# Score maxima ahead of the low-order queries, scores in rounds over three key groups in other PSUM banks, and idle matmuls on a constant operand

## Chip, cores and metric

One Trainium2 chip, one kernel launched on 8 cores at once, no communication between them. Each core computes 256 of the 2,048 rows. The metric is the device time of the slowest core, in microseconds (us).

## The reference, cut to what matters

```python
x = x + xattn(layernorm(x), ctx, ctx, Wq, bq, Wk, bk, Wv, bv, Wo, bo)   # 16 heads, 8 wide, 32 keys
x = x + ffn(layernorm(x), We, be, Wg, bg)            # 8 experts, top 2
x = x + compress(ctx, layernorm(x), conv_w, conv_b)  # memory shift with a strided convolution
x = x + moe(layernorm(x), w_router, w1, w2, w3)      # 8 experts, top 2, hidden width 176

def xattn(q, k, v, ...):
    Q, K, V = heads(q @ Wq + bq), heads(k @ Wk + bk), heads(v @ Wv + bv)
    attn = softmax(einsum('bhqd,bhkd->bhqk', Q, K) / sqrt(8))
    return merge(einsum('bhqk,bhkd->bhqd', attn, V)) @ Wo + bo
```

x is 4 x 512 x 128 and ctx 4 x 32 x 128, all float32. The change touches only the attention layer and the idle matmuls at the start.

## The kernel before

The kernel is written by hand, engine by engine. Each engine (SyncE for DMAs, GpSimd, ScalarE, VectorE, TensorE) has its own list of instructions, which it runs strictly in that order; semaphores tie the lists together. A core's 256 rows are two tiles of 128, HEAD (0) and TAIL (1), always taken in `ORDER = (TAIL, HEAD)`.

The start. VectorE zeroes `idle_operand` (L538), and TensorE, which waits for that (L724), runs `keep_clock(bank[5], WAKE)`: 15 matmuls of 256 columns whose result is read by nobody, only to keep the engine running. Meanwhile x arrives, VectorE and GpSimd make its layernorm (xn, L476), TensorE transposes TAIL (L730), does one more idle matmul, computes the keys (L734), transposes HEAD (L730), does two more idle matmuls (`STAY`, L735), and then the queries of TAIL and HEAD (L738), two passes each. ScalarE copies the transposed rows (x1T, L384) and turns the queries into their high-order part q_hi (L388).

Precision. Matmuls of scores run on a reduced-precision float type in parts: a high part and the rest, the low part. A score is K_hi q_hi + K_hi q_lo + K_lo q_hi. VectorE makes K_all_hi (L566), KT_lo (L571) and q_lo (L575); GpSimd makes K_all_lo (L327).

The softmax. TensorE multiplies q_hi by K_all_hi for all heads and keys with the queries on the partitions (`maxima`, L741, 512 columns). VectorE takes from that, for each query and head, the negated maximum over the keys (negmax, L580). TensorE transposes negmax (L768), ScalarE copies it (negmaxT, L392). The scores proper are computed the other way round, keys on the partitions, in four key groups c = 0 to 3 of four heads each, one PSUM bank for each (`ps_scores`). A group takes three matmuls of 256 columns for the parts, and one that adds the negated maximum (`less_maxima`, L764). ScalarE takes the exponential of each group (probsT, L395), and TensorE multiplies by the values: 16 small matmuls (`values`, L791), two for each group and tile. V_aug (L583) holds the values; a column of ones in it yields the denominators. VectorE divides (L596, L598), TensorE transposes (L807) and applies Wo (L814), after it has laid x plus bias in the bank (L810). TensorE's list has the HEAD transposition (L807) ahead of the TAIL output (L814).

In the kernel before, VectorE makes q_lo ahead of negmax. TensorE has the values' projection (L748, L750) between the two maxima, and then takes the high and low parts of the groups in this order, with the transposed maxima set in between:

```python
            pe.wait_ge(q_lo, TILES)
            high_key_scores(0)      # K_hi q_hi and K_hi q_lo
            transposed_maxima(TAIL)
            high_key_scores(1)
            pe.wait_ge(KT_lo, 1)
            high_key_scores(2)
            pe.wait_ge(K_all_lo, 1)
            low_key_scores(0)       # K_lo q_hi
            transposed_maxima(HEAD)
            low_key_scores(1); low_key_scores(2)
            pe.wait_ge(V_ready, 1)
            high_key_scores(3); low_key_scores(3)
            pe.wait_ge(maxT_ready, TILES)   # then less_maxima of all four
```

Of the kernel before, what the change touches and what calls it, by code (L numbers as in the profile page):

```python
# [14 lines left out]
def block_program(nc, x_rows, qk_pack, bias_rows, vo_pack, ffn0_pack, be, conv_pack, ctx_rows, w13_pack, w2_pack, out):  # L15
    f32 = mybir.dt.float32
    f32r = mybir.dt.float32r
    ALU = mybir.AluOpType
    ACT = mybir.ActivationFunctionType
    AX = mybir.AxisListType  # L20
# [5 lines left out]
    P = 128  # L26
    D = 128
    TILES = x_rows.shape[1] // D
    S = TILES * P
    H = 16  # L30
# [2 lines left out]
    NKEY = 2 * ctx_rows.shape[0]  # L33
    NC4 = H * NKEY // P
    H4 = H // NC4
    WAKE, STAY = 15, 2
    E = be.shape[0]
    EH = w2_pack.shape[1]
    NCH = EH // P
# [10 lines left out]
    HEAD, TAIL = 0, 1  # L50

    ORDER = (TAIL, HEAD)
# [22 lines left out]
    hi, lo = 0, 1  # L75
# [4 lines left out]
    with es:  # L80
        def sb(name, shape, dt=f32):
            return es.enter_context(nc.sbuf_tensor(name, shape, dt))

        def sem(name):
            return es.enter_context(nc.semaphore(name))

        def flat(v):
            names = " ".join("abcd"[:len(v.shape) - 1])
            return v.rearrange(f"p {names} -> p ({names})")
# [11 lines left out]
        head_mask = sb("head_mask", [P, H])  # L101
        key_head_mask = sb("key_head_mask", [P, H4])

        idle_operand = sb("idle_operand", [P, S], f32r)
        minus_half = sb("minus_half", [P, TILES])
        scratch = sb("scratch", [P, 2])

# [26 lines left out]
        K_all = [sb(f"K_all_{s}", [P, H, NKEY], f32r) for s in ("hi", "lo")]  # L134
        V_aug = sb("V_aug", [P, NC4, H4, VW])
        x1T = sb("x1T", [P, S])
        q_p = [sb(f"q_{s}", [P, S], f32r) for s in ("hi", "lo")]
        negmax = sb("negmax", [P, TILES, H])
# [49 lines left out]
        bank = [pair[i - i % 2][:, i % 2, :] for i in range(6)]  # L188
        bank += [es.enter_context(nc.psum_tensor(f"bank{i}", [P, 512], f32)) for i in (6, 7)]
        ps_keys, ps_values = bank[0], bank[1]  # L190
        ps_x1T, ps_q, ps_max = {HEAD: bank[2], TAIL: bank[3]}, {HEAD: bank[6], TAIL: bank[7]}, {HEAD: bank[4], TAIL: bank[5]}
        ps_scores = [bank[6], bank[7], bank[0], bank[1]]
        ps_maxT = {HEAD: bank[2], TAIL: bank[3]}
        ps_pv, ps_aT, ps_o = {HEAD: bank[2], TAIL: bank[3]}, {HEAD: bank[6], TAIL: bank[7]}, {HEAD: bank[4], TAIL: bank[5]}
        ps_xT = {HEAD: bank[0], TAIL: bank[1]}
        ps_bg = bank[3]
        ps_logits = [bank[2], bank[4]]
# [12 lines left out]
        rows_zeroed, pads_zeroed, seed_ready, ident_ready, head_rows_ready, ones_ready, masks_ready, places_ready = (  # L210
            sem(s) for s in ("rows_zeroed", "pads_zeroed", "seed_ready", "ident_ready", "head_rows_ready", "ones_ready", "masks_ready",
                             "places_ready"))

        idle_ready, eps_ready = sem("idle_ready"), sem("eps_ready")
        w1_first_hi, x_bo_ready = sem("w1_first_hi"), sem("x_bo_ready")
        negmaxT_zeroed, gateT_zeroed, convZ_zeroed = sem("negmaxT_zeroed"), sem("gateT_zeroed"), sem("convZ_zeroed")

        k_psum, KT_hi, KT_lo, K_all_hi, K_all_lo, v_psum, V_ready = (sem(s) for s in (
            "k_psum", "KT_hi_s", "KT_lo_s", "K_all_hi_s", "K_all_lo_s", "v_psum", "V_ready"))
        x1T_psum, x1T_ready, q_psum, q_hi, q_lo, max_psum, negmax_ready, e_psum, probs_ready, pv_psum, attn_ready = (  # L220
            sem(s) for s in ("x1T_psum", "x1T_ready", "q_psum", "q_hi_s", "q_lo_s", "max_psum", "negmax_ready", "e_psum",
                             "probs_ready", "pv_psum", "attn_ready"))
        maxT_psum, maxT_ready, aT_psum, aT_ready, o_psum = (sem(s) for s in (
            "maxT_psum", "maxT_ready", "aT_psum", "aT_ready", "o_psum"))
# [28 lines left out]
        def turn(t):  # L253

            return ORDER.index(t) + 1

        def cols(t):
            return slice(P * t, P * t + P)
# [186 lines left out]
        def _(dve):  # L445
# [89 lines left out]
                                  ).then_inc(gate_ready[k], 1)  # L535


            dve.memset(idle_operand[:, :].bitcast(f32), 0.0).then_inc(idle_ready, 1)  # L538
            dve.memset(scratch[:, :], 0.0).then_inc(seed_ready, 1)
            dve.memset(rows[:, :], 0.0).then_inc(rows_zeroed, 1)  # L540
            dve.memset(bn[:, :, :, STATS:STATS + 2], 0.0).then_inc(eps_ready, 1)
# [19 lines left out]
            for t in ORDER:  # L561
# [9 lines left out]
            dve.scalar_tensor_tensor(KT_p[lo][:, :], ps_keys[:, 0:NKEY], bk_col, KT_p[hi][:, :].bitcast(f32), ALU.add,  # L571
                                     ALU.subtract).then_inc(KT_lo, 1)
            for t in ORDER:
                dve.wait_ge(q_hi, turn(t))
                dve.scalar_tensor_tensor(q_p[lo][:, cols(t)], ps_q[t][:, 0:P], bq_col, q_p[hi][:, cols(t)].bitcast(f32),  # L575
                                         ALU.add, ALU.subtract).then_inc(q_lo, 1)

            for t in ORDER:
                dve.wait_ge(max_psum, turn(t))
                dve.tensor_reduce(negmax[:, t, :], ps_max[t][:, :].rearrange("p (h k) -> p h k", h=H), AX.X, ALU.max,  # L580
                                  negate=True).then_inc(negmax_ready, 1)
            dve.wait_ge(v_psum, 1)
            dve.tensor_tensor(V_aug[:, :, :, 0:DK], ps_values[:, 0:D].rearrange("p (c h k) -> p c h k", c=NC4, h=H4),  # L583
                              key_head_mask[:, :].unsqueeze(1).unsqueeze(3).broadcast_to([P, NC4, H4, DK]), ALU.mult
# [122 lines left out]
        def _(pe):  # L707
# [9 lines left out]
            def keep_clock(free_bank, n):  # L717


                for _ in range(n):  # L720
                    pe.matmul(free_bank[:, 0:S], idle_operand[:, 0:P], idle_operand[:, :], start=True, stop=True)  # L721


            pe.wait_ge(idle_ready, 1)  # L724
            keep_clock(bank[5], WAKE)

            pe.wait_ge(ident_ready, 1)
            for t in ORDER:
                pe.wait_ge(xn_ready[0], turn(t))
                pe.transpose(ps_x1T[t][:, 0:P], xn[0][:, t, :], ident).then_inc(x1T_psum, 1)  # L730
                if turn(t) == 1:
                    keep_clock(bank[5], 1)
                    pe.wait_ge(ld_qk, 16)
                    pe.matmul(ps_keys[:, 0:NKEY], Wk, ctxT, start=True, stop=True).then_inc(k_psum, 1)  # L734
            keep_clock(bank[5], STAY)  # L735
            for t in ORDER:
                pe.wait_ge(x1T_ready, turn(t))
                pe.matmul(ps_q[t][:, 0:P], Wq, x1T[:, cols(t)], start=True, stop=True).then_inc(q_psum, 1)  # L738
            def maxima(t):
                pe.wait_ge(q_hi, turn(t))  # L740
                pe.matmul(ps_max[t][:, :], q_p[hi][:, cols(t)], flat(K_all[hi][:, :, :]), start=True, stop=True  # L741
                          ).then_inc(max_psum, 1)

            pe.wait_ge(K_all_hi, 1)
            maxima(TAIL)
            pe.wait_ge(ones_ready, 1)
            pe.wait_ge(ld_rows, 16)
            pe.matmul(ps_values[:, 0:D], ones[:, :], bv, start=True, stop=False)  # L748
            pe.wait_ge(ld_vo, 16)
            pe.matmul(ps_values[:, 0:D], ctxT_heads, Wv, start=False, stop=True).then_inc(v_psum, 1)  # L750
            maxima(HEAD)

            def group(w, c):
                return flat(w[:, H4 * c:H4 * c + H4, :])

            def high_key_scores(c):
                pe.matmul(ps_scores[c][:, 0:S], group(K_all[hi], c), q_p[hi][:, :], start=True, stop=False)
                pe.matmul(ps_scores[c][:, 0:S], group(K_all[hi], c), q_p[lo][:, :], start=False, stop=False)

            def low_key_scores(c):  # L760
                pe.matmul(ps_scores[c][:, 0:S], group(K_all[lo], c), q_p[hi][:, :], start=False, stop=False)

            def less_maxima(c):
                pe.matmul(ps_scores[c][:, 0:S], group(head_rows, c), negmaxT[:, :], start=False, stop=True).then_inc(e_psum, 1)  # L764

            def transposed_maxima(t):
                pe.wait_ge(negmax_ready, turn(t))
                pe.transpose(ps_maxT[t][0:H, 0:P], negmax[:, t, :], ident).then_inc(maxT_psum, 1)  # L768

            pe.wait_ge(q_lo, TILES)  # L770
            high_key_scores(0)
            transposed_maxima(TAIL)
            high_key_scores(1)
            pe.wait_ge(KT_lo, 1)
            high_key_scores(2)
            pe.wait_ge(K_all_lo, 1)
            low_key_scores(0)
            transposed_maxima(HEAD)
            low_key_scores(1)
            low_key_scores(2)  # L780
            pe.wait_ge(V_ready, 1)
            high_key_scores(3)
            low_key_scores(3)
            pe.wait_ge(head_rows_ready, 1)
            pe.wait_ge(maxT_ready, TILES)
            for c in range(NC4):
                less_maxima(c)

            def values(c, t):
                at = c * H4 * VW  # L790
                last = pe.matmul(ps_pv[t][:, at:at + H4 * VW], probsT[:, c, cols(t)], flat(V_aug[:, c, :, :]),  # L791
                                 start=True, stop=True)
                if c == NC4 - 1:
                    last.then_inc(pv_psum, 1)


            for c, t in [(0, TAIL), (0, HEAD)] + [(c, TAIL) for c in range(1, NC4)] + [(c, HEAD) for c in range(1, NC4)]:
                if t == TAIL:
                    pe.wait_ge(probs_ready, c + 1)
                values(c, t)  # L800


            pe.wait_ge(x_bo_ready, 1)
# [45 lines left out]
            for t in ORDER:  # L849
                pe.wait_ge(xT_lo[0], turn(t))  # L850
                last = pe.matmul(ps_logits[0][:, E * t:E * t + E], xT_p[0][lo][:, cols(t)], ffn0_p[hi][:, at],
                                 start=False, stop=(turn(t) == TILES))
# [180 lines left out]
```

## Time and profile before

| what | us |
|---|---|
| median of 3 runs (lowest, highest) | 45.28 (45.19, 45.53) |
| the profiled execution, whole | 45.09 |
| its span on the slowest core, core 4 | 43.3 |
| its span on the fastest cores, 3 and 5 | 42.6 |
| TensorE busy on core 4 | 38.3 (88%) |
| VectorE, GpSimd, ScalarE busy on core 4 | 28.9, 23.9, 19.5 |

The span runs from a core's first to its last instruction. The profiled execution took 1.8 us more than the span of its slowest core. Matmuls overlap one another, so the distance from one start to the next says what a matmul costs, and its own duration what the reader of its result waits.

### The profile page before, as it was taken

The numbers are of one execution on the slowest core, as the hardware profiler recorded it, in microseconds if no ns is written. First come the engines' busy times: TensorE is split into PE (matmuls) and PEld (weight loads), VectorE is DVE, ScalarE is ACT, GpSimd is POOL, SyncE is SP. The second block draws the span as 40 slices with busy tenths as digits, with TensorE's granted clock in tenths as the row PEclk, the third lists the DMA queues.
The fourth block names the chain that finished last, engine by engine and source line by source line (L and its number), as shares of the span: only waits on it lengthen the run. The fifth ranks groups of instructions, "written<-read, shape, count | busy, mean of one in ns | idle before, by whom it ended". The sixth has DMA issues, their size and how long they took to land.

```text
span 43.3 us, 802 instructions; the slowest of 8 cores (42.6 to 43.3 us)
## 1 busy us (share of the span) xinstructions
PE 38.3 (88%) x260; PEld 34.6 (80%) x260; DVE 28.9 (67%) x112; ACT 19.5 (45%) x52; POOL 23.9 (55%) x35
## 2 busy tenths in 40 slices
PE   0999997998999989999999999699999999999600
PEld 0999895896987959778998985499999999999200
DVE  2757486995073877999876697519549999994000
ACT  3950225045605547379960101604997999100300
POOL 5707205979992089629943245992393499910000
PEclk9999999999999999999999999999999999999999
DMA  0265989799998820000000000000000000000012
GB/s 0 74 199 30 290 300 261 203 270 312 291 340 306 292 91 15 0 8 0 0 0 0 0 0 0 0 8 0 0 0 0 15 0 0 0 0 0 0 44 77
DMA packets 1350, 3.71 MB, mean 86 GB/s; under 512 B 169, under 2 KB 578, under 8 KB 1346
## 3 DMA queue, kind: packets, MB, share of 16 engines
q1 hardware_dynamic: 1346, 3.66, 29.3%
q8 instruction: 2, 0.03, 0.3%
q14 instruction: 2, 0.02, 0.1%
HBM read 3.53 MB, written 0.13 MB: 84 GB/s over the span
## 4 chain that ended last, share of the span: by engine, by line
PE 78%; DVE 5%; ACT 4%; issue 3%; POOL 3%; POOLq 0%
PE banks L721 10%; PE banks L711 8%; PE banks L715 7%; PE banks L712 7%; PE bank L952 5%; PE banks L791 5%; PE banks L878 4%; POOL rstd L308 3%; PE bank L712 2%; PE bank L711 2%; PE bank L715 2%; PE banks L741 2%; PE banks L830 2%; DVE xc L469 1%; DVE bn L460 1%
## 5 line engine op out<-in xcount | busy, mean ns | idle before, releaser
L312 POOL TENSOR_TENSOR w_lo<-w_in,w_hi 128x384 fp32r<-128x384 f32 (+2 forms) x7 | 8.8, 1279 | 3.2 <-DVE gate_wide L533 1.6
L308 POOL TENSOR_TENSOR rstd<-mean_var,minus_half 128x1 f32<-128x1 f32 (+1 forms) x7 | 4.0, 569 | 6.1 <-DVE mean_var L465 6.1
L711 PE MATMUL banks<-x1T_hi,w_hi 128*128 128x256 f32 x22 | 6.4, 290 | 0.4 <-ACT x1T_hi L368 0.4
L721 PE MATMUL banks<-idle_operand 128*128 128x256 f32 x20 | 5.4, 428 | 1.2 <-DVE idle_operand L538 1.2
L715 PE MATMUL banks<-x1T_lo,w_hi 128*128 128x256 f32 x22 | 6.2, 281 | 0.0
L712 PE MATMUL banks<-x1T_hi,w_lo 128*128 128x256 f32 x22 | 6.1, 278 | 0.0
L721 PEld LDWEIGHTS banks<-idle_operand 128*128 128x128 f32 x20 | 4.5, 318 | 1.2 <-DVE idle_operand L538 1.2
L357 POOL TENSOR_TENSOR hidden_lo<-hidden,hidden_hi 128x512 fp32r<-128x512 f32 x3 | 3.9, 1296 | 1.4 <-ACT hidden_hi L435 1.3
L711 PEld LDWEIGHTS banks<-x1T_hi,w_hi 128*128 128x128 f32 x22 | 4.1, 188 | 0.6 <-ACT x1T_hi L368 0.6
L682 DVE TENSOR_TENSOR gated<-banks,silu_h 128x512 f32<-128x512 f32 (+1 forms) x6 | 3.8, 638 | 1.1 <-ACT silu_h L431 1.1
L715 PEld LDWEIGHTS banks<-x1T_lo,w_hi 128*128 128x128 f32 x22 | 4.1, 188 | 0.0
L712 PEld LDWEIGHTS banks<-x1T_hi,w_lo 128*128 128x128 f32 x22 | 4.1, 188 | 0.0
L689 DVE TENSOR_TENSOR hidden<-bank,gated 128x512 f32<-128x512 f32 (+1 forms) x6 | 3.9, 647 | 0.2
L431 ACT ACTIVATE silu_h<-banks 128x256 f32<-128x256 f32 x11 | 3.7, 384 | 0.5 <-PE banks L715 0.3
L363 ACT ACTIVATE w_hi<-w_in 128x640 fp32r<-128x640 f32 (+1 forms) x4 | 3.1, 779 | 0.0
L312 POOL TENSOR_TENSOR ffn_lo<-ffn_in,ffn_hi 128x512 fp32r<-128x512 f32 (+1 forms) x2 | 2.7, 1349 | 0.4 <-DVE ffn_hi L589 0.4
L952 PE MATMUL bank<-hidden,w_in 128*128 128x256 f32 x10 | 2.5, 379 | 0.0
L878 PE MATMUL banks<-weighted,diagonals 128*128 128x128 f32 x16 | 2.4, 284 | 0.0
L327 POOL TENSOR_TENSOR K_all_lo<-KT_lo,head_mask 128x512 fp32r<-128x512 f32 x1 | 1.0, 1047 | 2.3 <-DVE KT_lo L571 2.3
L460 DVE BATCH_NORM_STATS2 bn<-banks 128x6 f32<-128x128 f32 x4 | 1.2, 299 | 1.5 <-PE banks L899 0.7
L878 PEld LDWEIGHTS banks<-weighted,diagonals 128*128 128x128 f32 x16 | 2.1, 189 | 0.1
L791 PEld LDWEIGHTS banks<-V_aug,probsT 128*128 128x128 f32 x16 | 1.9, 191 | 0.3 <-ACT probsT L395 0.3
(187 smaller groups left out, 99.9 us busy)
## 6 DMA issues: line engine op xcount, KB each, us to landing
w_in<-w_pack SPq DMA_DIRECT2D x3, 704.0 KB, 9.5
ffn_in<-ffn_pack SPq DMA_DIRECT2D x1, 520.0 KB, 4.0
vo_in<-vo_pack SPq DMA_DIRECT2D x1, 256.0 KB, 2.7
conv_w<-conv_pack SPq DMA_DIRECT2D x1, 256.0 KB, 11.0
qk_in<-qk_pack SPq DMA_DIRECT2D x1, 160.0 KB, 2.3
x<-x_rows SPq DMA_DIRECT2D x1, 128.0 KB, 2.1
out<-yT SPq DMA_DIRECT2D x1, 128.0 KB, 1.7
rows<-bias_rows SPq DMA_DIRECT2D x1, 1.0 KB
```

The source lines that it names most:

```text
L308: pool.tensor_tensor(rstd[:, k, at], mean_var[:, k, at, 1], minus_half[:, at], ALU.pow).then_inc(rstd_ready[k], 1)
L312: pool.tensor_tensor(part[lo][:, at], whole[:, at], part[hi][:, at].bitcast(f32), ALU.subtract).then_inc(low_ready, 1)
L357: pool.tensor_tensor(hidden_p[lo][:, PAIRS[n], :], hidden[:, PAIRS[n], :], hidden_p[hi][:, PAIRS[n], :].bitcast(f32), ALU.subtract).then_i ...
L682: dve.tensor_tensor(gated[:, PAIRS[n], :], h_banks(PAIRS[n], 1), silu_h[:, PAIRS[n], :], ALU.mult).then_inc(gated_ready, 1)
L689: dve.tensor_tensor(hidden[:, PAIRS[n], :], ps_gate[:, 0:S].unsqueeze(1).broadcast_to([P, width, S]), gated[:, PAIRS[n], :], ALU.mult).the ...
L711: pe.matmul(o, lhs[hi], rhs[hi], start=start, stop=False)
L712: pe.matmul(o, lhs[lo], rhs[hi], start=False, stop=False)
L715: return pe.matmul(o, lhs[hi], rhs[lo], start=False, stop=stop)
L721: pe.matmul(free_bank[:, 0:S], idle_operand[:, 0:P], idle_operand[:, :], start=True, stop=True)
L791: last = pe.matmul(ps_pv[t][:, at:at + H4 * VW], probsT[:, c, cols(t)], flat(V_aug[:, c, :, :]), start=True, stop=True)
L878: last = pe.matmul(ps_mix[t][:, 0:D], ident, weighted[:, t, e - DVE_E, :], start=(e == DVE_E), stop=(e == E - 1))
L952: pe.matmul(ps_y[:, 0:S], w2_in[:, P * c:P * c + P], hidden[:, c, :], start=False, stop=(c == SECOND[-1])).then_inc(y_psum, 1)
```

## The change

Four edits. `idle_operand` is no longer a tensor in SBUF which VectorE zeroes, but a view of a constant 0.0 which the framework writes before the engines start; TensorE's wait for it goes, and its 15 idle matmuls can start at once. The two idle matmuls of `STAY` go. VectorE takes negmax of both tiles ahead of q_lo of both tiles. On TensorE the two maxima follow each other, ahead of the values' projection; the scores of groups 0, 1 and 2 run in rounds (high keys, low keys, low queries), with group 3 whole at the end; `values` runs tile by tile. The score groups, the transposed maxima, the values' products and the transposed attention use other banks.

```diff
-    WAKE, STAY = 15, 2
+    WAKE = 15
-        idle_operand = sb("idle_operand", [P, S], f32r)
+        idle_operand = nc.const_aps.tensor(0.0, [P, S], f32).bitcast(f32r)
-        ps_scores = [bank[6], bank[7], bank[0], bank[1]]
-        ps_maxT = {HEAD: bank[2], TAIL: bank[3]}
-        ps_pv, ps_aT, ps_o = {HEAD: bank[2], TAIL: bank[3]}, {HEAD: bank[6], TAIL: bank[7]}, {HEAD: bank[4], TAIL: bank[5]}
+        ps_scores = [bank[0], bank[2], bank[3], bank[7]]
+        ps_maxT = {HEAD: bank[4], TAIL: bank[5]}
+        ps_pv, ps_aT, ps_o = {HEAD: bank[6], TAIL: bank[1]}, {HEAD: bank[3], TAIL: bank[2]}, {HEAD: bank[4], TAIL: bank[5]}
-            dve.memset(idle_operand[:, :].bitcast(f32), 0.0).then_inc(idle_ready, 1)
             for t in ORDER:
+                dve.wait_ge(max_psum, turn(t))
+                dve.tensor_reduce(negmax[:, t, :], ...).then_inc(negmax_ready, 1)
+            for t in ORDER:
                 dve.wait_ge(q_hi, turn(t))
                 dve.scalar_tensor_tensor(q_p[lo][:, cols(t)], ...).then_inc(q_lo, 1)
-            for t in ORDER:
-                dve.wait_ge(max_psum, turn(t))
-                dve.tensor_reduce(negmax[:, t, :], ...).then_inc(negmax_ready, 1)
-            pe.wait_ge(idle_ready, 1)
             keep_clock(bank[5], WAKE)
-            keep_clock(bank[5], STAY)
             maxima(TAIL)
+            maxima(HEAD)
             # the four matmuls of the values' projection
-            maxima(HEAD)
+            pe.wait_ge(KT_lo, 1)
+            for c in range(NC4 - 1):
+                high_scores(c)          # K_hi q_hi
+            transposed_maxima(TAIL)
+            pe.wait_ge(K_all_lo, 1)
+            for c in range(NC4 - 1):
+                low_key_scores(c)       # K_lo q_hi
+            transposed_maxima(HEAD)
+            pe.wait_ge(q_lo, TILES)
+            pe.wait_ge(head_rows_ready, 1)
+            low_query_scores(0)         # K_hi q_lo
+            pe.wait_ge(maxT_ready, TILES)
+            less_maxima(0)
+            for c in range(1, NC4 - 1):
+                low_query_scores(c)
+                less_maxima(c)
+            high_scores(NC4 - 1)
+            low_key_scores(NC4 - 1)
+            low_query_scores(NC4 - 1)
+            less_maxima(NC4 - 1)
+            pe.wait_ge(V_ready, 1)
-            for c, t in [(0, TAIL), (0, HEAD)] + [(c, TAIL) for c in range(1, NC4)] + [(c, HEAD) for c in range(1, NC4)]:
-                if t == TAIL:
+            for t in ORDER:
+                for c in range(NC4):
                     pe.wait_ge(probs_ready, c + 1)
-                values(c, t)
+                    values(c, t)
```

## Rows read from the trace of the kernel before

**Rows 1.** The cores: span of each, then its mean granted TensorE clock

```profile
core 4: 43.3 us, clock 1.000
core 5: 42.6 us, clock 1.000
core 7: 43.2 us, clock 1.000
```

**Rows 2.** Chain that ended last, core 4: start, length, what

```profile
1.19 3.57 PE banks L721 x15
...
10.31 0.39 ACT probsT L395
...
10.75 1.98 PE banks L791 x16
```

**Rows 3.** Timeline, core 4, VectorE's first instruction: start, length, [idle before <- releaser]

```profile
0.86 0.27 DVE L538 MEMSET idle_operand<- 128x256 f32 x1 [0.86 <-PEq L1023]
```

**Rows 4.** Stretches of core 4: length, busy time of engines, then PEclk (granted clock)

```profile
1.00:2.00 1.00, 0.81 (x4) 0.81 (x4) 0.75 (x9) 1.00 (x1) 0.76 (x5) 1.00 0.19 44
8.00:9.00 1.00, 1.00 (x10) 0.88 (x9) 1.00 (x2) 0.13 (x1) 0.94 (x5) 1.00 0.80 248
```

**Rows 5.** Query matmuls' weight loads (shortest/median/longest ns), core 4, then core 5

```profile
L738 PEld LDWEIGHTS bank<-x1T,qk_in x4: 237/330/333, 5.9 to 6.5; 128*128 128x128 f32 x4
L738 PEld LDWEIGHTS bank<-x1T,qk_in x4: 186/189/189, 5.4 to 5.9; 128*128 128x128 f32 x4
```

**Rows 6.** Timeline of TensorE, core 4

```profile
4.65 0.44 PE L730 MATMUL banks<-diagonals,xn 128*128 128x128 f32 x1
6.06 0.85 PE L738 MATMUL bank<-x1T,qk_in 128*128 128x128 f32 x4
7.24 0.47 PE L741 MATMUL banks<-K_all_hi,q_hi 128*128 128x512 f32 x1 [0.32 <-ACT q_hi L388]
7.55 0.38 PE L748 MATMUL banks<-rows,ones 128*128 128x128 f32 x2
7.91 0.48 PE L741 MATMUL banks<-K_all_hi,q_hi 128*128 128x512 f32 x1
8.23 0.28 PE L757 MATMUL bank<-q_hi,K_all_hi 128*128 128x256 f32 x1
...
8.73 0.28 PE L758 MATMUL bank<-q_lo,K_all_hi 128*128 128x256 f32 x1
8.85 0.28 PE L757 MATMUL banks<-q_hi,K_all_hi 128*128 128x256 f32 x1
...
9.20 0.27 PE L768 MATMUL banks<-diagonals,negmax 128*16 128x128 f32 x1
9.92 0.48 PE L764 MATMUL bank<-negmaxT,head_rows 128*128 128x256 f32 x2
```

**Rows 7.** Timeline of ScalarE and VectorE, core 4

```profile
5.88 0.28 ACT L384 ACTIVATE x1T<-banks 128x128 f32<-128x128 f32 x1 [0.47 <-PE banks L730]
6.73 0.62 ACT L388 ACTIVATE q_hi<-bank,qk_in 128x128 fp32r<-128x128 f32 x2 [0.58 <-PE bank L738]
7.13 0.61 DVE L575 SCALAR_TENSOR_TENSOR q_lo<-bank,qk_in,q_hi 128x128 fp32r<-128x128 f32 x2 [0.32 <-ACT q_hi L388]
7.75 1.37 DVE L580 TENSOR_REDUCE negmax<-banks 128x16 f32<-128x512 f32 x2
```

**Rows 8.** Timeline of TensorE and ScalarE, core 5

```profile
6.42 0.47 PE L741 MATMUL banks<-K_all_hi,q_hi 128*128 128x512 f32 x1 [0.15 <-ACT q_hi L388]
9.13 0.48 PE L764 MATMUL bank<-negmaxT,head_rows 128*128 128x256 f32 x2
9.96 1.98 PE L791 MATMUL banks<-V_aug,probsT 128*128 128x36 f32 x16
5.91 0.76 ACT L388 ACTIVATE q_hi<-bank,qk_in 128x128 fp32r<-128x128 f32 x2 [0.18 <-PE bank L738]
```

**Rows 9.** Timeline of GpSimd, core 4: its first wait after the low parts of the weights

```profile
15.36 0.71 POOL L308 TENSOR_TENSOR rstd<-mean_var,minus_half 128x2 f32<-128x2 f32 x1 [2.08 <-DVE mean_var L465]
```

More of the change, by code:

```diff
@@ L212, in block_program @@
                              "places_ready"))
-        idle_ready, eps_ready = sem("idle_ready"), sem("eps_ready")
+        eps_ready = sem("eps_ready")
         w1_first_hi, x_bo_ready = sem("w1_first_hi"), sem("x_bo_ready")
@@ L573, in _ @@
             for t in ORDER:
+                dve.wait_ge(max_psum, turn(t))
+                dve.tensor_reduce(negmax[:, t, :], ps_max[t][:, :].rearrange("p (h k) -> p h k", h=H), AX.X, ALU.max,
+                                  negate=True).then_inc(negmax_ready, 1)
+            for t in ORDER:
                 dve.wait_ge(q_hi, turn(t))
@@ L576, in _ @@
                                          ALU.add, ALU.subtract).then_inc(q_lo, 1)
-            for t in ORDER:
-                dve.wait_ge(max_psum, turn(t))
-                dve.tensor_reduce(negmax[:, t, :], ps_max[t][:, :].rearrange("p (h k) -> p h k", h=H), AX.X, ALU.max,
-                                  negate=True).then_inc(negmax_ready, 1)
             dve.wait_ge(v_psum, 1)
@@ L750, in _, with high_scores, low_query_scores @@
             pe.matmul(ps_values[:, 0:D], ctxT_heads, Wv, start=False, stop=True).then_inc(v_psum, 1)
-            maxima(HEAD)
             def group(w, c):
                 return flat(w[:, H4 * c:H4 * c + H4, :])
-            def high_key_scores(c):
+            def high_scores(c):
                 pe.matmul(ps_scores[c][:, 0:S], group(K_all[hi], c), q_p[hi][:, :], start=True, stop=False)
-                pe.matmul(ps_scores[c][:, 0:S], group(K_all[hi], c), q_p[lo][:, :], start=False, stop=False)
             def low_key_scores(c):
                 pe.matmul(ps_scores[c][:, 0:S], group(K_all[lo], c), q_p[hi][:, :], start=False, stop=False)
+            def low_query_scores(c):
+                pe.matmul(ps_scores[c][:, 0:S], group(K_all[hi], c), q_p[lo][:, :], start=False, stop=False)
             def less_maxima(c):
@@ L768, in transposed_maxima @@
                 pe.transpose(ps_maxT[t][0:H, 0:P], negmax[:, t, :], ident).then_inc(maxT_psum, 1)
-            pe.wait_ge(q_lo, TILES)
[L771 to L780, printed above, removed]
-            pe.wait_ge(V_ready, 1)
[L782 to L787, printed above, removed]
+            pe.wait_ge(KT_lo, 1)
[6 more added lines that the diff above has]
+            transposed_maxima(HEAD)
+            pe.wait_ge(q_lo, TILES)
+            pe.wait_ge(head_rows_ready, 1)
[9 more added lines that the diff above has]
+            less_maxima(NC4 - 1)
+            pe.wait_ge(V_ready, 1)
             def values(c, t):
```

## Prediction

> **What bounds the kernel now.** I read the cores first [rows 1]: the metric is the slowest core, here core 4 at 43.3 us, and core 5, with the same program, needs 42.6. The reader should ask what the 0.7 us are. The chain of waits on core 4 [rows 2] begins with the 15 idle matmuls and stays almost wholly on TensorE through the attention: the scores, one exponential on ScalarE (10.31), the 16 small value matmuls (10.75). The granted-clock column reads 1.00 throughout [rows 4], the 2.4 GHz level, but the durations contradict it for the start: a 128x128 weight load of the queries took 330 ns at the median on core 4, 189 on core 5 [rows 5]. On core 4 TensorE was at the lower level, 1.2 GHz, until about 6.6 us, where the shortest of its four loads (237 ns) lies between the two kinds; core 5 had reached the upper one before its own queries. The idle matmuls ran at 3.57 / 15 = 0.24 us apiece before that [rows 2].
>
> What the late rise costs is read where both cores start the same instruction: `less_maxima(0)` at 9.92 on core 4 and at 9.13 on core 5 [rows 6, 8], 0.79 us apart, and the spans end 0.7 apart [rows 1]. So (a) what the attention stage loses reaches the end nearly whole, and (b) the time depends on which core gets its clock last.
>
> **The sum: what the head of the chain gives.** The idle matmuls start at 1.19 [rows 2] behind VectorE's memset, which starts at 0.86 and takes 0.27 [rows 3]. Started by the same release as that memset, they begin at 0.75 to 0.86; I take 0.8, so 0.4 us earlier. They end 0.4 earlier too, near 4.3. Nothing follows from that directly: the first transposition, at 4.65 [rows 6], waits for xn, which comes from x's DMA, VectorE and GpSimd.
>
> The two idle matmuls of `STAY` stand ahead of the TAIL queries. At the lower level they cost 2 x 0.21 us. The TAIL queries then start near 5.6 in place of 6.06 on core 4. The HEAD queries gain less, as x1T of HEAD is ready at 5.88 + 0.28 = 6.16 [rows 7] either way. With it they start near 6.3, and q_hi of HEAD ends near 7.27 where it ends now at 6.73 + 0.62 = 7.35: 0.08 gained. On core 5, at the upper level, both idle matmuls fit into the wait for x1T of HEAD, so q_hi of HEAD stays at 5.91 + 0.76 = 6.67 [rows 8]: nothing gained.
>
> **The sum: the reordered scores.** I follow the HEAD tile, as it sets the end: the TAIL output stands in TensorE's list behind the HEAD transposition, so an earlier TAIL waits for HEAD.
> - `maxima(HEAD)` now starts 0.14 after q_hi of HEAD, the distance of 7.24 on core 4 [rows 6] from the end of the TAIL q_hi, some 0.37 after 6.73 [rows 7]. Core 4: 7.41 (before 7.91). Core 5: 6.81 (before 7.09: it followed `maxima(TAIL)` at 6.42 [rows 8] by the 0.67 of rows 6, 7.91 - 7.24).
> - The values' projection is moved behind it: 7.55 - 7.24 = 0.31, then four matmuls of 0.11, which is 0.75 to the first score matmul in place of 8.23 - 7.91 = 0.32 [rows 6]. Core 4: 8.16 (before 8.23). Core 5: 7.56 (before 7.41, by the same 0.32).
> - From there six matmuls at 8.85 - 8.73 = 0.12 [rows 6] and one transposition at about 0.15 come before the HEAD maxima's transposition: 0.86. Core 4: 9.02 (before 9.20 [rows 6]). Core 5: 8.42 (before 8.41, by 0.72 back from 9.13). VectorE isn't late: negmax of both tiles takes 1.37 [rows 7], from about 7.3 on core 4 to 8.66.
> - From that transposition to `less_maxima(0)` it is 9.92 - 9.20 = 0.72, through ScalarE's copy [rows 6]. It stays. q_lo, 0.61 behind negmax, is ready near 9.3 on core 4, and `low_query_scores(0)` fits in before. So `less_maxima(0)` comes at 9.74 on core 4 (0.18 earlier) and 9.14 on core 5 (unchanged). TensorE has nothing to do for about half a microsecond here: in the kernel before, the low parts and group 3 filled this gap.
> - Behind it now stand the three `less_maxima`, two low-query matmuls and group 3's three: 9 x 0.118 = 1.06 to the first value matmul. Before it is 10.75 - 9.92 = 0.83 on core 4 and 9.96 - 9.13 = 0.83 on core 5, bound by the first exponential [rows 2, 6, 8]. The work moved out of the gap costs 0.23.
> - The value matmuls: TAIL's group 3 needs the last exponential, which by 0.26 to 0.28 for each follows closely; I find it just hidden. 0 to 0.05, and 0.02 off for the first one's wait. The HEAD products end with the last of 16 in both orders.
>
> Total at the end of the HEAD products, with the clock's rise where it was: core 4, -0.18 + 0.23 = +0.05; core 5, +0.01 + 0.22 = +0.2. The same 0.2 holds for core 7, 43.2 us [rows 1], whose queries ran at the upper level as well: 43.4.
>
> **The clock's rise.** With the idle matmuls 0.4 earlier I expect the rise up to 0.4 earlier on a core that is late. The price of a late rise: core 5 had it by about 4.1, core 4 at 6.6, for 0.79 us, 0.32 for each us. 0.4 x 0.32 = 0.13 off on the slowest cores. Bounds: 0 to 0.4 x 0.5, half of it, as an engine at half speed can lose no more.
>
> **Other edits.** VectorE loses a memset of 0.27 [rows 3] at a time when it then waits for x: nothing. The new banks: every bank is still read by someone before it is written anew, and the waits that guard it stand further back in the list; nothing, bounds 0 and +0.1 (one wait on an exponential, of which 0.39 is the duration [rows 2]). VectorE's casts of the first FFN's weights start up to 0.2 later on core 4, and GpSimd's low parts behind them; GpSimd waits 2.08 us for VectorE before its next urgent instruction [rows 9], which covers it; without that cover it would be the 0.2. Reading the idle operand from one repeated element: nothing in this trace shows such a matmul; bounds -0.1 to +1 (a quarter of the idle matmuls' 3.57 us), and I take 0, since idle matmuls read zeros in both cases and 0.3 us lie between their end and the transposition.
>
> **Forecast.** Slowest core: 43.3 to 43.4, less 0.13 = 43.2 to 43.3. With the 1.8 around it that is 45.1, against 45.09 profiled. The median of the runs shown lies 0.19 above that execution: **45.3 us**, range of this case 44.9 to 45.8. About 1% (0.45 us) is what a measurement of this kernel can tell from no change.
>
> **Rivals.**
> - *All rises early.* If 0.4 us of earlier work brings the last core's rise to where core 5 has it, all cores look like core 5 plus 0.2: 42.8 to 42.9, so 44.6 to 44.8 after 1.8, and 44.7 to 44.9 as a median. For it: the idle matmuls run unbroken longer before anything interrupts them. Against: the cores of one execution differ by 2.5 us in the rise though all start at 1.19, so something other than the start decides. Together with a HEAD tile that gains more than I find (the half microsecond of gap closing, if the HEAD transposition came by up to 0.36 earlier, when negmax is ready): 44.5. Chance 0.18.
> - *A rise lost, slower.* The engine is now less occupied in the stretch in which the late cores rise: 0.3 us of nothing between 4.3 and 4.65, then two idle matmuls fewer (0.43), then gaps before the queries of HEAD and before `maxima(HEAD)`. If on one of eight cores the rise at 6.6 doesn't come and it comes some 3 us later, that core pays 3 x 0.32 to 3 x 0.5 = 1 to 1.5 us: 46.3 to 46.8. It decides from a rise that is more than about 1.5 us later on any core. For it: the two matmuls removed are the ones next to the latest rise. Against: real work fills much of that stretch, and every core rose in the trace. The Trainium skill (TensorE: Matmul & The Clock Gate, "What's actually happening") says that the gate sets the clock by how busy TensorE has recently been, the rule that speaks against this change; that the late cores rose while matmuls followed one another agrees with it, but no row shows one that failed to rise. Chance 0.17.
> - *The rounds cost more than I find.* If group 3's exponential or the casts end last, another 0.3 to 0.4: 45.7 to 46.0, slower without the clock's help. For it: the 1.06 us behind `less_maxima(0)` are serial. Chance 0.13.
>
> **Chances.** The forecast's case has 0.52; its range lies within 1% but for its ends. Faster by over 1% 0.19, within 1% 0.53, slower by over 1% 0.28. The range for 8 in 10 takes in most of the fast rival, the third one and the lower edge of the lost rise: 44.7 to 46.3.
>
> **What would show it.** On the slowest core of the changed kernel: idle matmuls from 0.8; the TAIL queries by 5.6; the two maxima apart by more than the 0.31 that TensorE needs; a gap of about 0.5 us ahead of `less_maxima(0)`; the first value matmul 1.06 behind it; TAIL's products some 0.2 earlier and HEAD's no earlier than now. Weight loads of 330 ns beyond 7 us on some core mean the lost rise. I am wrong if HEAD doesn't set the end, if the idle matmuls change their pace, or if the rise moves otherwise than by a few tenths.

## The result and the profile after

The changed kernel is slower: 46.4 us median (45.95 to 46.6, 4 runs) against 45.39 (45.19 to 45.53, 4 runs) for the kernel before, ratio 1.0241 with a 95% interval of 1.017 to 1.0311: slower, clear of the noise, though whether by more or less than 2% isn't decided. The ratio leaves out executions over 1.5% above the fastest of the same kernel and two in which several cores of a die had mean granted clocks of 0.94 to 0.98 (45.95 us of this kernel, 47.42 us of the fifth experiment), and the cores of these two are not counted below either. The forecast was 45.3, range 44.7 to 46.3. A lost rise of the clock, which the experiments show to be the cause, was on record as the second rival, at a chance of 0.17.

The cores first: span of each, then its mean granted clock, in the changed kernel.

```profile
core 0: 44.4 us, clock 0.995
core 1: 43.1 us, clock 1.000
core 2: 43.1 us, clock 1.000
core 3: 42.9 us, clock 1.000
core 4: 42.9 us, clock 0.995
core 5: 42.7 us, clock 1.000
core 6: 42.9 us, clock 0.996
core 7: 43.2 us, clock 1.000
```

Seven cores lie between 42.7 and 43.2, no slower than in the kernel before (42.6 to 43.3 [rows 1]). One core alone makes the time: 44.4, and 46.3 for the execution. So the question isn't what the change costs a core, but what happened to core 0. A mean over the cores, or the profile of any other core, would have shown little: the mean of the eight spans grew by 0.25.

TensorE on core 0 (start, length, idle time before and its releaser):

```profile
0.78 3.54 PE L719 MATMUL banks<-const-float32-0.0 128*128 128x256 f32 x15 [0.78 <-PEq L1024]
4.58 0.45 PE L727 MATMUL banks<-diagonals,xn 128*128 128x128 f32 x1 [0.26 <-DVE xn L476]
...
5.57 1.37 PE L734 MATMUL bank<-x1T,qk_in 128*128 128x128 f32 x4
6.75 1.44 PE L737 MATMUL banks<-K_all_hi,q_hi 128*128 128x512 f32 x2
7.99 0.63 PE L745 MATMUL banks<-rows,ones 128*128 128x128 f32 x2
...
8.70 0.99 PE L753 MATMUL banks<-q_hi,K_all_hi 128*128 128x256 f32 x3
...
10.77 0.39 PE L762 MATMUL banks<-negmaxT,head_rows 128*128 128x256 f32 x1 [0.24 <-ACT negmaxT L392]
...
11.94 1.05 PE L792 MATMUL banks<-V_aug,probsT 128*128 128x36 f32 x8
12.82 1.06 PE L792 MATMUL bank<-V_aug,probsT 128*128 128x36 f32 x8
```

And on core 5:

```profile
0.78 3.27 PE L719 MATMUL banks<-const-float32-0.0 128*128 128x256 f32 x15 [0.78 <-PEq L1024]
4.66 0.30 PE L727 MATMUL banks<-diagonals,xn 128*128 128x128 f32 x1 [0.62 <-DVE xn L476]
...
5.33 0.94 PE L734 MATMUL bank<-x1T,qk_in 128*128 128x128 f32 x4
6.37 0.86 PE L737 MATMUL banks<-K_all_hi,q_hi 128*128 128x512 f32 x2
7.07 0.38 PE L745 MATMUL banks<-rows,ones 128*128 128x128 f32 x2
...
7.43 0.59 PE L753 MATMUL banks<-q_hi,K_all_hi 128*128 128x256 f32 x3
...
8.33 0.27 PE L766 MATMUL banks<-diagonals,negmax 128*16 128x128 f32 x1
...
8.96 0.38 PE L762 MATMUL banks<-negmaxT,head_rows 128*128 128x256 f32 x1
...
10.12 1.05 PE L792 MATMUL banks<-V_aug,probsT 128*128 128x36 f32 x8
11.00 1.06 PE L792 MATMUL bank<-V_aug,probsT 128*128 128x36 f32 x8
```

Both start at 0.78. Up to the queries they differ by 0.24 us (5.57 and 5.33), at `less_maxima(0)` by 1.81 (10.77 and 8.96). The same two matmuls of the values' projection take 0.63 on core 0 and 0.38 on core 5. Their weight loads say why (shortest/median/longest ns; first core 0, L745 and L759, then core 5, L745):

```profile
L745 PEld LDWEIGHTS banks<-rows,ones x2: 331/332/333, 7.6 to 8.0; 128*128 128x128 f32 x2
L759 PEld LDWEIGHTS banks<-q_lo,K_all_hi x3: 188/189/189, 10.1 to 11.1; 128*128 128x128 f32 x3
```

```profile
L745 PEld LDWEIGHTS banks<-rows,ones x2: 189/189/189, 6.8 to 7.1; 128*128 128x128 f32 x2
```

Core 0 was at the lower clock level (330 ns, 1.2 GHz) until its loads fell to 189 ns near 10 us; the other seven had risen by 6.2. In the kernel before, the last core had risen by 6.6 us [rows 5]. The granted-clock column is silent on it: of core 0 it says 1.00 for a stretch that lies wholly ahead of the rise (length, busy time of TensorE's matmuls and loads, VectorE, ScalarE, GpSimd, then the granted clock, the share of the DMA engines and GB/s):

```profile
6.70:9.90 3.20, 3.20 (x13) 2.63 (x12) 2.39 (x8) 0.37 (x1) 2.44 (x5) 1.00 0.95 286
```

New in both timelines is the bracket on the first transposition: TensorE was idle for 0.26 and 0.62 us before it. All eight cores have it, 0.20 to 0.62; here core 3, then core 7, which lost nothing:

```profile
4.53 0.44 PE L727 MATMUL banks<-diagonals,xn 128*128 128x128 f32 x1 [0.20 <-DVE xn L476]
4.68 0.45 PE L727 MATMUL banks<-diagonals,xn 128*128 128x128 f32 x1 [0.37 <-DVE xn L476]
```

So the length of the gap doesn't say which core is hit; core 0's is among the shortest. In the kernel before, the idle matmuls ran on until 4.76 on every core that was still at the lower level, with no gap [rows 2, 6]. Only cores that had risen already finish them sooner: core 2 had 0.17 us.

### The profile page after: what moved, and what is told of

Read it like the earlier page. It is cut to its first block, busy times and chain, and to the rows that moved or that the text cites. A ratio compares the mean times of both kernels' runs of the same rounds, so it can differ in the third digit from the quotient of the medians.

```text
span 44.4 us, 798 instructions; the slowest of 8 cores (42.7 to 44.4 us)
## 1 busy us (share of the span) xinstructions
PE 39.8 (89%) x258; PEld 35.4 (80%) x258; DVE 28.4 (64%) x111; ACT 19.7 (44%) x52; POOL 23.9 (54%) x35
## 4 chain that ended last, share of the span: by engine, by line
PE 71%; DVE 8%; DMA 5%; POOL 4%; issue 3%; ACT 3%; POOLq 0%
PE banks L709 7%; PE banks L713 7%; PE banks L710 7%; PE bank L953 5%; DMA x<-x_rows 5%; PE banks L879 4%; POOL rstd L308 4%; PE banks L737 3%; PE bank L734 3%; DVE bn L460 2%; PE bank L709 2%; PE bank L710 2%; PE bank L713 2%; PE bank L792 2%; PE banks L792 2%
## 5 line engine op out<-in xcount | busy, mean ns | idle before, releaser
L719 PE MATMUL banks<-const-float32-0.0 128*128 128x256 f32 x18 | 4.6, 424 | 0.8 <-PEq L1024 0.8
L719 PEld LDWEIGHTS banks<-const-float32-0.0 128*128 128x128 f32 x18 | 3.9, 317 | 0.7 <-issue 0.7
```

## The experiments

Ten kernels, each timed beside the kernel before on the same chip, in three groups: 1 to 4, 5 to 8, 9 and 10. Where a core is late in some executions only, the ratio leaves out just what is looked for, so I give the median of all executions and count cores with a span above 44.0 us ("late cores"). The five late cores in the traces of the changed kernel and of experiments 1, 3 and 7 all ran at the lower level beyond 8 us. Where no trace was kept, a late core is known by its span alone. "Gap" means idle time of TensorE ahead of the first transposition on cores that haven't risen yet.

| kernel | gap | late cores | executions with one | median us | ratio |
|---|---|---|---|---|---|
| before | no | 1 of 504 | 1 of 63 | 45.30 to 45.35 | 1 |
| changed | yes | 4 of 24 | 3 of 3 | 46.4 | 1.0241 |
| 1: changed, two matmuls back | yes | 7 of 48 | 4 of 6 | 46.54 | 0.9965 |
| 2: before, two matmuls out | no | 3 of 48 | 3 of 6 | 45.94 | 0.9976 |
| 3: before, constant | yes | 6 of 48 | 4 of 6 | 46.37 | 0.996 |
| 4: order alone | no | 0 of 48 | 0 of 6 | 45.42 | 1.0021 |
| 5: changed, 17 | no | 0 of 88 | 0 of 11 | 45.24 | 0.9991 |
| 6: before, constant, 17 | no | 0 of 96 | 0 of 12 | 45.16 | 0.9963 |
| 7: before, 13 | yes | 11 of 96 | 9 of 12 | 46.64 | 0.9985 |
| 8: changed, 17, two back | no | 1 of 96 | 1 of 12 | 45.28 | 0.9993 |
| 9: before, 11 | yes, longer | 38 of 56 | 7 of 7 | 46.75 | 1.0313 |
| 10: as 6, one matmul more | no | 1 of 96 | 1 of 12 | 45.19 | 0.9968 |

**1. The two idle matmuls back in the changed kernel.**

```diff
+            keep_clock(bank[5], 2)
             for t in ORDER:
                 pe.wait_ge(x1T_ready, turn(t))
```

> The changed kernel with its two idle matmuls ahead of the TAIL queries restored, and nothing else. Theory: the changed kernel is slow because, with too little work on TensorE around 4.3 to 6.5 us, the clock of one or two cores does not rise by 6.6 us but only near 10 us; with the two matmuls back no core should be above 43.6 us, the slowest 43.3, and the ratio to the kernel before 1.00 (0.99 to 1.01). Rival: the new order of the scores costs the time; then it stays at 1.02 and all eight spans are alike and above 43.3.

Measured: late cores remain, 7 of 48, at 44.4 to 45.1 us; the other spans are 42.6 to 43.6. My own theory, that the two removed matmuls were what mattered, fell here. So did the rival that blames the order, since the spans aren't alike. In the trace, core 4 (44.5 us) is the late one: 0.50 us idle before its transposition, and loads of 333 ns at 8.6 to 8.8 us.

**2. The two idle matmuls out of the kernel before.**

```diff
-            keep_clock(bank[5], STAY)
```

> The kernel before with the two idle matmuls ahead of the TAIL queries removed, and nothing else. If their removal alone loses rises of the clock, some executions show cores at 44.4 to 44.8 us and the ratio is 1.01 to 1.025. If it takes the earlier start together with the removal (the gap between the end of the 15 idle matmuls and the first transposition), no core is above 43.5 and the ratio is 0.995 to 1.005. The rival that blames the order of the scores expects 1.00 too.

Measured: one late core in each of 3 executions of 6 (44.7 us each), none in the others. Their removal alone does seem to lose rises, without any gap: the kernel before had none late in the 88 cores timed beside it, and 1 in 504 in all. 3 of 48 is too few to tell the rate from the changed kernel's 4 of 24, and the kept trace is of an execution with none late.

**3. The constant in the kernel before.**

```diff
-        idle_operand = sb("idle_operand", [P, S], f32r)
+        idle_operand = nc.const_aps.tensor(0.0, [P, S], f32).bitcast(f32r)
-            dve.memset(idle_operand[:, :].bitcast(f32), 0.0).then_inc(idle_ready, 1)
-            pe.wait_ge(idle_ready, 1)
```

> The kernel before with the constant as idle operand and no wait for it, both idle matmuls kept: the early start alone. If the early start helps as I forecast, the slowest core gains about 0.13 us, ratio 0.995 to 1.00. If the gap that it opens ahead of the first transposition loses rises by itself, some cores show 44.2 us or more and the ratio is 1.01 to 1.02.

Measured: 6 of 48 late, in 4 of 6 executions. The early start alone, which I had booked as a gain, makes the loss. Its core 0 (44.9 us) shows a second form of it. Stretches of that core, in the columns explained above:

```profile
4.00:7.00 3.00, 2.02 (x13) 1.37 (x12) 1.66 (x5) 0.93 (x4) 0.72 (x2) 1.00 0.92 260
7.50:10.50 3.00, 3.00 (x16) 2.78 (x14) 2.41 (x6) 0.27 (x1) 2.56 (x6) 0.50 0.92 258
11.00:14.00 3.00, 2.88 (x24) 2.64 (x23) 0.51 (x2) 1.35 (x5) 2.70 (x3) 1.00 0.97 307
```

```profile
0.78 3.43 PE L720 MATMUL banks<-const-float32-0.0 128*128 128x256 f32 x15 [0.78 <-PEq L1021]
4.73 0.30 PE L728 MATMUL banks<-diagonals,xn 128*128 128x128 f32 x1 [0.53 <-DVE xn L476]
...
5.55 0.41 PE L732 MATMUL banks<-qk_in 128*128 128x32 f32 x2 [0.40 <-DMA qk_in<-qk_pack]
```

This core rose early (its transposition takes 0.30 us, as on core 5 above) and fell back later: the granted clock of the stretch from 7.5 to 10.5 is 0.50, the lower level, while TensorE is fully busy; and it is 1.00 again from 11. Here the granted clock column shows it; on core 0 of the changed kernel, which had not risen yet, it read 1.00. Before the fall TensorE was busy for only 2.02 of the 3.00 us from 4 to 7, with two waits: the gap of 0.53 us, and 0.40 us for the DMA that brings the keys' operands (qk_in), which the edit doesn't touch. Which of them brought the fall isn't shown. Core 5 of the changed kernel had risen early too, stood idle for 0.62 us, and didn't fall.

**4. The order of the scores alone**, with the idle operand, the wait and both matmuls of the kernel before.

> The order of maxima and scores and the banks of the changed kernel, with the idle operand zeroed by VectorE, the wait for it and both idle matmuls as in the kernel before. By my sum the order costs 0.05 to 0.2 us on each core and loses no rise: ratio 1.000 to 1.005. If the order is the cause of the loss, 1.02.

Measured: no late core, ratio 1.0021 (0.9995 to 1.0048), which is 0.1 us and can't be told from no change. The reordering neither gains nor explains the loss.

**5. The changed kernel with the gap closed.**

```diff
-    WAKE = 15
+    WAKE = 17
```

> The changed kernel with 17 idle matmuls at the start in place of 15, so that they end near 4.7 us, close to the first transposition at 4.6 to 4.7, and still without the two ahead of the TAIL queries. Theory: the gap of 0.3 to 0.5 us ahead of the first transposition, opened by the earlier start, loses most of the rises. Then this kernel has as few late cores (above 44 us) as the kernel before without its two idle matmuls, 0 to 2 in 6 executions, in place of 4 in 4. If it is the removed two matmuls that matter, it keeps one late core or more in most executions.

Measured: no late core in 88, ratio 0.9991 (0.9964 to 1.0018). Two more idle matmuls at the start undo the whole loss, with everything else of the change in place. In its trace, a core still at the lower level (core 3, 43.5 us) goes from the idle matmuls into the transposition without a bracket; cores that had risen early finish them sooner and stand idle all the same, as core 0 (42.8 us):

```profile
0.78 3.97 PE L719 MATMUL banks<-const-float32-0.0 128*128 128x256 f32 x17 [0.78 <-PEq L1024]
4.59 0.45 PE L727 MATMUL banks<-diagonals,xn 128*128 128x128 f32 x1
```

```profile
4.61 0.30 PE L727 MATMUL banks<-diagonals,xn 128*128 128x128 f32 x1 [0.29 <-DVE xn L476]
```

**6. The kernel before with the constant and 17 idle matmuls.**

```diff
-    WAKE, STAY = 15, 2
+    WAKE, STAY = 17, 2
```

> The kernel before with the constant operand, 17 idle matmuls started at once and the two later ones kept: an earlier start without the gap. Theory of the gap: no late core in 48 and a slowest core 0.0 to 0.15 us faster than before, ratio 0.996 to 1.000. If the earlier start harms by itself (it moves which cores rise when), late cores remain, as in 4 of 6 executions with the constant and 15.

Measured: no late core in 96, ratio 0.9963 (0.9934 to 0.9991): 0.17 us faster than the kernel before (0.04 to 0.30), a small gain. It is the fastest version found. Its timeline (core 1, a core of 43.4 us) has no idle bracket before the transposition:

```profile
0.78 3.97 PE L720 MATMUL banks<-const-float32-0.0 128*128 128x256 f32 x17 [0.78 <-PEq L1021]
4.68 0.44 PE L728 MATMUL banks<-diagonals,xn 128*128 128x128 f32 x1
```

Core 4 of the same trace got its xn later and stood idle for 0.27 us at the lower level; it rose near 6.8 us and took 43.8. So 17 closes the gap on most cores, not on every one.

**7. The gap without the early start.**

```diff
-    WAKE, STAY = 15, 2
+    WAKE, STAY = 13, 2
```

> The kernel before with 13 idle matmuls in place of 15: start at 1.19 as before, end near 4.3, so the gap ahead of the first transposition is there without an earlier start. Theory of the gap: late cores above 44 us in 3 or more of 6 executions. If it takes the earlier start, none.

Measured: 11 of 96 late, in 9 of 12 executions, median 46.64. Two idle matmuls fewer in the otherwise untouched kernel reproduce the loss, in the same group in which 5, 6 and 8 have 1 late core in 280: here on core 6, 44.9 us.

```profile
1.19 3.14 PE L721 MATMUL banks<-idle_operand 128*128 128x256 f32 x13 [1.19 <-DVE idle_operand L538]
4.68 0.44 PE L730 MATMUL banks<-diagonals,xn 128*128 128x128 f32 x1 [0.35 <-DVE xn L476]
...
L750 PEld LDWEIGHTS banks<-vo_in x2: 333/333/333, 8.1 to 8.3; 128*128 128x128 f32 x2
```

**8. The changed kernel with 17 and the two matmuls back.**

> The changed kernel with 17 idle matmuls at the start and the two ahead of the TAIL queries restored: gap closed, removed matmuls back, order of the scores as changed. Theory: no late core; what is left against the kernel before is the order of the scores, ratio 0.999 to 1.004, and 43.3 to 43.7 us on the slowest core. If the new order itself loses rises, late cores remain.

Measured: 1 late core in 96, ratio 0.9993 (0.9967 to 1.0019). By its span (45.1 us) that one core lost its rise without the gap, as one in 504 did with the kernel before (44.9 us).

**9. A longer gap.** `WAKE` 11 in the kernel before.

> The kernel before with 11 idle matmuls in place of 15: they end near 3.9, a gap of about 0.75 us ahead of the first transposition in place of 0.3 with 13 and none with 15. If the gap loses the rises, late cores (above 44 us) are at least as common as with 13, where 11 of 96 were late: 12 or more in 96, in nearly every execution. If 13 was an accident of those executions, fewer.

Measured: 38 of 56 late, in every execution, no core below 43.7 us, ratio 1.0313 (1.0277 to 1.035). The core that took longest, core 3, again with a column of 1.000:

```profile
core 3: 45.5 us, clock 1.000
```

```profile
1.19 2.72 PE L721 MATMUL banks<-idle_operand 128*128 128x256 f32 x11 [1.19 <-DVE idle_operand L538]
4.66 0.45 PE L730 MATMUL banks<-diagonals,xn 128*128 128x128 f32 x1 [0.76 <-DVE xn L476]
...
L757 PEld LDWEIGHTS banks<-q_hi,K_all_hi x2: 330/330/330, 10.2 to 11.5; 128*128 128x128 f32 x2
```

With 0.76 us idle it was still at the lower level at 11.5 us. The loss grows with the gap: 1 of 504, 11 of 96, 38 of 56 late cores for 15, 13 and 11 idle matmuls.

**10. One more idle matmul ahead of the first maxima**, on top of kernel 6.

```diff
+            keep_clock(bank[5], 1)
             pe.wait_ge(K_all_hi, 1)
             maxima(TAIL)
```

> The version with the constant, 17 idle matmuls and the old order of the scores (ratio 0.996), with one more idle matmul between the HEAD queries and the first maxima, where TensorE is idle for 0.3 us. If the idle time of that stretch still delays rises, the slowest core gains another 0.1 us, ratio 0.994; if not, the ratio stays at 0.996 (0.993 to 1.000), since 0.11 us of work fits into the wait.

Measured: 0.9968 (0.9947 to 0.9989), the same as kernel 6 within the intervals, and 1 late core in 96. Filling that wait gains nothing.

Taken together: with the gap, the changed kernel and experiments 1, 3 and 7 had 28 late cores of 216; without it, experiments 4, 5, 6, 8 and 10 had 2 of 424. The early start by itself (6), the number of idle matmuls (3 has 15, as before) and the order (4) are excluded. So the cause of the changed kernel's loss is shown: with a pause of 0.2 to 0.6 us between the idle matmuls and the first transposition, on some cores the clock rises only near 9.5 to 10.6 us (core 0 of the changed kernel, core 4 of experiment 1, cores 0 and 6 of experiment 7), in place of 7.3 at the latest in the traces of the kernels without the gap, and one core of eight sets the time. It is a matter of chance for each core: most cores with the pause rise as before. The Trainium skill (TensorE: Matmul & The Clock Gate, "What's actually happening") has the gate follow how busy TensorE has recently been, and the counts for 15, 13 and 11 agree. The same section puts the variation of the moment of the rise at about half a microsecond either way; the rise came between about 4.1 and 6.6 us in one execution of the kernel before, so here the measurement decides.

Two things stay open. One is whether the pause has to stand where it does: no experiment puts it elsewhere, so it may be any idle time of that size ahead of the rise that counts. The other is the part of the two removed matmuls. Out of the kernel before, they cost 3 of 48 late cores without a gap; with the early start and 17 idle matmuls, their absence cost none in 88. What protects that kernel wasn't separated.

## Why the prediction was wrong, step by step

- *Start of the idle matmuls*: 0.8 forecast, 0.78 measured. Right. Reading a repeated constant changes nothing in their pace: 3.54 us for 15 on core 0, 3.57 before [rows 2].
- *"Nothing follows from that directly"*: this is the step that failed. I asked only whether the transposition would start earlier, and it can't. The 15 matmuls ended 0.4 us earlier and left TensorE idle, and experiments 3 and 7 show that this alone loses rises. The sum took 0.13 us off the slowest core for the early start (43.2 to 43.3); the slowest core took 44.4, over 1.1 more.
- *The clock's rise*: "with the idle matmuls 0.4 earlier I expect the rise up to 0.4 earlier". Not borne out. With the gap, one rise came near 10 us. Kernel 6, without it, was 0.17 us faster where 0.13 was forecast, but its trace doesn't show the way there: its last core rose near 6.9 us, against 6.6 in the kernel before. By what it gains stays open. The price was sized well: core 0 rose about 6.3 us after core 5 (near 9.9 and 3.6) and reached `less_maxima(0)` 1.81 later, 0.29 for each us against 0.32 forecast.
- *The rival of the lost rise* had the mechanism and the price: "46.3 to 46.8" against 46.3, 46.5 and 46.6 in the three executions of the changed kernel. It named the pause and the two matmuls as places; experiments 1 and 5 show that in the changed kernel it is the pause. Its chance was too low. I held against it that every core had risen in the trace. Eight rises in one execution say little of an event that need happen on only one core in eight to set the time: at 4 of 24 cores it did so in all three executions.
- *TAIL queries by 5.6*: 5.57 on core 0. Right.
- *Maxima to first score matmul*: 0.75 forecast. On core 5 it is 0.31 + (7.43 - 7.07) = 0.67.
- *HEAD's transposition to `less_maxima(0)`*: 0.72 forecast, 8.96 - 8.33 = 0.63 measured on core 5.
- *`less_maxima(0)` to the first value matmul*: 1.06 forecast, 10.12 - 8.96 = 1.16 on core 5 and 11.94 - 10.77 = 1.17 on core 0. The previous three lines nearly cancel. The order as a whole was forecast at 0.05 to 0.2 a core; experiment 4 gives 0.1, from none to 0.2. That agrees and is no sharper.
- *A gap of about half a microsecond ahead of `less_maxima(0)`*: half of that on core 0, 0.24 us before L762. On core 5, `low_query_scores(0)` didn't fit in before, as I had it, but waited for q_lo: its weight load stood idle for 0.42 us.
- *HEAD sets the end, TAIL's gain is lost*: on core 5 HEAD's products end at 12.06, and at 11.94 in the kernel before, 0.1 later where 0.2 was forecast. No span is shorter. Consistent with experiment 4, not tested apart.
- *VectorE's later casts, the banks*: no cost is seen; the seven other spans are those of before.

## What to carry to other kernels

Let idle matmuls that are to bring TensorE's clock up reach to the first real instruction: when their start moves earlier, their number has to grow, here from 15 to 17. Count their end, not only their start. On eight cores the time is that of the unluckiest clock, so a chance of about a tenth per core decides the median (11 of 96 cores, 9 of 12 executions in experiment 7); read the spans of all cores over several executions before explaining a slower one by its instructions. And when a rival has a price far larger than the gain, test its condition (here: is there any new idle time before the last rise?) and don't count one clean trace as evidence against it.

## What the hardware showed that I had not expected

- With a pause of 0.26 to 0.59 us after 3.1 to 3.5 us of unbroken matmuls, four cores stayed at the lower level until 9.5 to 10.6 us; with 0.76 us one stayed there beyond 11.5. The seven other cores of the changed kernel, with pauses of 0.20 to 0.62, rose by 6.2.
- A core that had risen was back at the lower level while TensorE was fully busy, from 7.5 to 10.5 us on core 0 of experiment 3, after a stretch (4 to 7 us) in which TensorE was busy for 2.02 of 3.00 us.
- The mean granted clock doesn't show a rise that comes late: 0.995 on the late core 0 of the changed kernel, and 0.995 on core 4, which took 42.9 us. The durations of the weight loads show it, 330 against 189 ns.
